# Value products of attention one in three fp32r passes for two head groups, and 21 key products of 500 columns

### Which function is being tuned?

```python
# layer 0, x: 56 x 256, ctx: 1500 x 256, one sequence on a core
k = rmsnorm((ctx @ Wk + bk).reshape(1500, 4, 128))      # and q alike, 16 heads
v = (ctx @ Wv + bv).reshape(1500, 4, 128)
probs = softmax(q @ k.T / sqrt(128) + mask)             # per head, 56 x 1500
x = x + tanh(g_xattn[0]) * ((probs @ v) @ Wo)
x = x + tanh(g_ffn[0]) * ternary_ffn(layernorm(x))
# layer 1
k1, v1 = ctx @ Wk1.T + bk1, ctx @ Wv1.T + bv1           # 1500 x 256 each
x = x + tanh(g_xattn[1]) * layernorm(attention(x, k1, v1))
x = x + tanh(g_ffn[1]) * mixture_of_experts(x)
```

### What was edited?

For head groups 2 and 3 (all pairs but pair 0 of group 2) both operands of the value products are split into a high and a low fp32r part, and each product is three fp32r passes (high x high, low V x high, high V x low) instead of one fp32 product. ScalarE writes the high parts of V (once for a group) and of each pair of probabilities, VectorE subtracts to get the low parts. `heads_out(0)` moves from inside `values(3)` to ahead of it. 21 pairs of 250-column key products of the second layer become one of 500 columns each. The first two blocks of the experts' weights, whose place V's high part and the low probabilities now use, are loaded behind the output projection instead of behind the first projections. ScalarE's order is written out, with each `exp(6)` and `probs_out(2, ...)` turned.

```diff
-DVE_PAIRS = ((2,), (1, 2))
+DVE_PAIRS = ((2,), (1, 2), (), ())
+SPLIT_PAIRS = ((), (), (1, 2, 3, 4, 5), (0, 1, 2, 3, 4, 5))
+WHOLE_KEYS = ((0, 0), (0, 1), (1, 0), (1, 1), (2, 0), (2, 1), (3, 0))
@@ sync
-            sp.wait_ge(k_done, NC)
-            sp.wait_ge(v_done, NC)
-            for b in range(EARLY):
-                load_w1(b)
...
             for k in range(2):
                 sp.dma_start(w2t[:TAIL, k, :], ...).then_inc(tail_in, 16)
+            for b in range(EARLY):
+                load_w1(b)
@@ scalar
-                    act.copy(pT[r % TSETS], probs_columns(r)).then_inc(pt_copied, 1)
+                    act.copy((pT_hi if r in SPLIT_PAIRS[gk] else pT)[r % TSETS], probs_columns(r)).then_inc(pt_copied, 1)
+            def values_high(gk):
+                act.wait_ge(v_copied, NC)
+                act.copy(high_values(gk), values_of(V, gk)).then_inc(v_copied, 1)
...
+            ternary(1)
+            values_high(2)
+            probs_out(1, (0,))
+            exp(4)
+            exp(5)
+            probs_out(1, range(3, PAIRS))
+            weights_abs(2)
+            values_high(3)
+            exp(6)
+            probs_out(2, range(3))
+            exp(7)
+            probs_out(2, range(3, PAIRS))
+            ternary(2)
+            probs_out(NKV - 1, range(PAIRS))
@@ tensor
+                def split_product(r):
+                    if r == SPLIT_PAIRS[gk][0]:
+                        pe.wait_ge(v_low, gk - FIRST_SPLIT + 1)
+                    pe.wait_ge(pt_copied, copies_before(gk, r, False))
+                    hi, lo = pT_hi[r % TSETS], pT_lo[r % TSETS]
+                    v_high, v_rest = v_hi[:CH, gk - FIRST_SPLIT], v_lo[:CH, :, gk * HD:(gk + 1) * HD]
+                    for m, (vv, pp) in enumerate(((v_high, hi), (v_rest, hi), (v_high, lo))):
+                        if m == 2:
+                            wait_copied(r)
+                        for cc in range(2):
+                            c = 2 * r + cc
+                            mm = pe.matmul(ps[6 + gk % 2][:, 0:QG], vv[:, c, :], pp[:, cc, :],
+                                           start=c == 0 and m == 0, stop=c == NC - 1 and m == 2)
+                    return mm
...
                     if r == TSETS - 1 and gk == NKV - 1:
-                        heads_out(0)
                         heads_out(2)
...
             pe.wait_ge(s_masked, UNITS * NSB)
+            heads_out(0)
             values(NKV - 1)
...
-                        for j in range(2):
-                            mm = pe.matmul(ps[6 + i % 2][:, j * PW:(j + 1) * PW], w[:, kc, o * P:(o + 1) * P], t[:, 2 * n + j, kc, :], ...)
+                        js = ((0, 2),) if (i, kc) in WHOLE_KEYS else ((0, 1), (1, 2))
+                        for j0, j1 in js:
+                            mm = pe.matmul(ps[6 + i % 2][:, j0 * PW:j1 * PW], w[:, kc, o * P:(o + 1) * P], t[:, 2 * n + j0:2 * n + j1, kc, :], ...)
@@ vector
+            def probs_low(gk, rs_):
+                for r in rs_:
+                    dve.wait_ge(pt_copied, copies_before(gk, r, False))
+                    dve.tensor_tensor(pT_lo[r % TSETS], probs_columns(r), pT_hi[r % TSETS].bitcast(F32), ALU.subtract).then_inc(pt1_copied, 1)
+            def values_low(gk):
+                dve.wait_ge(v_copied, NC + gk - FIRST_SPLIT + 1)
+                dve.tensor_tensor(values_of(v_lo, gk), values_of(V, gk), high_values(gk).bitcast(F32), ALU.subtract).then_inc(v_low, 1)
...
                 if gk == 3:
                     weight_scales(2, 7, slice(2, 3))
+                    probs_low(2, (1, 2))
                 normalise(2 * gk)
+                if gk == 3:
+                    probs_low(2, (3, 4, 5))
                 normalise(2 * gk + 1)
...
+                if gk == 2:
+                    values_low(2)
                 outputs_out(gk - 1)
-            for r in DVE_PAIRS[1]:
-                probs_out(NKV - 1, r)
+            values_low(3)
+            probs_low(3, (0, 1, 2))
             dve.wait_ge(w_hi, 2 * KC + 1)
             dve.tensor_tensor(wl_lo[:, :, :], ...).then_inc(wl_split, 1)
+            probs_low(3, (3, 4, 5))
```

More of the change, by code:

```diff
@@ L50 @@
 PAIRS = NC // 2
-DVE_PAIRS = ((2,), (1, 2))
+DVE_PAIRS = ((2,), (1, 2), (), ())
+SPLIT_PAIRS = ((), (), (1, 2, 3, 4, 5), (0, 1, 2, 3, 4, 5))
+FIRST_SPLIT = 2
 KV = 2 * NKV * HD
@@ L146, in flamingo_program @@
         V = at("v", KT, [NC, NKV * HD])
+        v_lo = at("v_lo", KT, [NC, NKV * HD], F32R)
         w_dump = at("f_w_magnitudes", KT + (NC - 2) * NKV * HD, [FW], BF16)
@@ L168, in flamingo_program @@
         chi = at("ctx_hi", 2 * W0 + CW, [NP, KC, PW], F32R)
+        v_hi = at("v_hi", 0, [NKV - FIRST_SPLIT, NC, HD], F32R)
+        pT_lo = [at(f"probsT_lo_{n}", (NKV - FIRST_SPLIT) * NC * HD + 2 * n * QG, [2, QG], F32R)[:CH] for n in range(TSETS - 1)]
         wl_raw = at("w1kv_raw", 2 * (W0 + CW), [KC, 2 * H])
@@ L235, in flamingo_program @@
         pT = [at(f"probsT_{n}", 2 * n * QG, [2, QG])[:CH] for n in range(TSETS - 1)]
+        pT_hi = [at(f"probsT_hi_{n}", 2 * n * QG, [2, QG], F32R)[:CH] for n in range(TSETS - 1)]
         p.append(at("p1_last", 0, [2, KC * QR])[:, :, :])
@@ L274, in flamingo_program @@
         pT.append(at("probsT_last", 0, [2, QG])[:CH])
+        pT_hi.append(at("probsT_hi_last", 0, [2, QG], F32R)[:CH])
+        pT_lo.append(sb("probsT_lo_last", [P, 2, QG], F32R)[:CH])
         o1 = at("o1T", 0, [H1 // HR, TP])
@@ L293, in flamingo_program @@
         gsel = sb("gates_of_half", [P, EPH])
-        gT = sb("gatesT", [NE, TP])
+        gT = xn[:NE, 0:TP]
         psum = ctx.enter_context(nc.psum_tensor("psum", [P, 8, 512], F32))
@@ L342, in flamingo_program @@
                 "first_block_copy", "first_block_sum"))
+        v_low = sem("v_lo")
         XC_T, ONES_ROW, BETA_PART, DELTA_T, DELTA_PART = range(1, 6)
@@ L355, in copies_before, with values_of, high_values @@
         def copies_before(gk, r, on_vector):
-            pairs = [(j, i) for j in range(NKV) for i in range(PAIRS) if (i in DVE_PAIRS[j > 0]) == on_vector]
+            pairs = [(j, i) for j in range(NKV) for i in range(PAIRS)
+                     if i in SPLIT_PAIRS[j] or (i in DVE_PAIRS[j]) == on_vector]
             return pairs.index((gk, r)) + 1
+        def values_of(tile, gk):
+            first = 2 * SPLIT_PAIRS[gk][0]
+            return tile[:CH, first:, gk * HD:(gk + 1) * HD]
+        def high_values(gk):
+            return v_hi[:CH, gk - FIRST_SPLIT, 2 * SPLIT_PAIRS[gk][0]:, :]
         def inter_columns(m):
@@ L624, in _ @@
             values_out(NC - 1)
[L625 to L640, removed]
+            probs_out(0, (0,))
+            exp(2)
+            probs_out(0, (1,))
+            exp(3)
+            probs_out(0, range(3, PAIRS))
+            ternary(0)
+            ternary(1)
[12 more added lines that the diff above has]
+            probs_out(NKV - 1, range(PAIRS))
             act.preload_act_table(ACT.Silu)
@@ L854, in wait_copied @@
                 def wait_copied(r):
-                    if r in DVE_PAIRS[gk > 0]:
+                    if r in DVE_PAIRS[gk] or r in SPLIT_PAIRS[gk]:
                         pe.wait_ge(pt1_copied, copies_before(gk, r, True))
@@ L858, in wait_copied @@
                         pe.wait_ge(pt_copied, copies_before(gk, r, False))
+                def split_product(r):
[12 more added lines that the diff above has]
+                    return mm
                 def product(r):
+                    if r in SPLIT_PAIRS[gk]:
+                        return split_product(r)
                     wait_copied(r)
@@ L956, in keys1 @@
                     for m, (t, w) in enumerate(THREE(chi, clo, wl_hi, wl_lo)):
-                        for j in range(2):
-                            mm = pe.matmul(ps[6 + i % 2][:, j * PW:(j + 1) * PW], w[:, kc, o * P:(o + 1) * P], t[:, 2 * n + j, kc, :],
-                                           start=kc == 0 and m == 0 and j == 0, stop=kc == KC - 1 and m == 2, skip_group_check=True)
+                        js = ((0, 2),) if (i, kc) in WHOLE_KEYS else ((0, 1), (1, 2))
+                        for j0, j1 in js:
+                            mm = pe.matmul(ps[6 + i % 2][:, j0 * PW:j1 * PW], w[:, kc, o * P:(o + 1) * P],
+                                           t[:, 2 * n + j0:2 * n + j1, kc, :],
+                                           start=kc == 0 and m == 0 and j0 == 0, stop=kc == KC - 1 and m == 2, skip_group_check=True)
                 if last == KC:
@@ L1332, in probs_out @@
                 dve.tensor_copy(pT[r % TSETS], probs_columns(r)).then_inc(pt1_copied, 1)
+            def probs_low(gk, rs_):
+                for r in rs_:
+                    dve.wait_ge(pt_copied, copies_before(gk, r, False))
+                    dve.tensor_tensor(pT_lo[r % TSETS], probs_columns(r), pT_hi[r % TSETS].bitcast(F32), ALU.subtract
+                                      ).then_inc(pt1_copied, 1)
+            def values_low(gk):
+                dve.wait_ge(v_copied, NC + gk - FIRST_SPLIT + 1)
```

(4 more changed lines are left out.)

### Where does the old version spend its time?

The page is one execution under the profiler, slowest core; times in us unless marked ns, Lnnn a source line. Parts: engine busy times, 40 slices in busy tenths (PEclk is TensorE's granted clock), DMA queues, the critical chain, the costliest instruction groups (busy, mean ns, idle before and its releaser), DMA issues.

```text
span 176.1 us, 4020 instructions; the slowest of 8 cores (174.6 to 176.1 us)
## 1 busy us (share of the span) xinstructions
PE 171.6 (97%) x1640; PEld 139.6 (79%) x1640; DVE 121.9 (69%) x337; ACT 94.2 (53%) x151; POOL 44.9 (25%) x48
## 2 busy tenths in 40 slices
PE   7999999999999999999999999999999999999994
PEld 7778877487877799898999998999999863336993
DVE  0476887879999996957875056785899657699000
ACT  3464456358984699492791515832699704202220
POOL 0006996828970082000210020001220002600000
PEclk9999999999999999999999999999999999999999
DMA  6899999700000393989918979929600059700000
GB/s 164 207 289 323 324 339 248 175 11 2 0 4 0 84 309 92 268 221 303 291 49 227 273 198 352 298 76 201 130 4 4 4 179 291 217 0 4 0 4 15
DMA packets 14388, 27.19 MB, mean 154 GB/s; under 512 B 767, under 2 KB 11441, under 8 KB 13346
## 3 DMA queue, kind: packets, MB, share of 16 engines
q1 hardware_dynamic: 13866, 26.59, 53.0%
q10 hardware_dynamic: 504, 0.35, 1.0%
HBM read 26.88 MB, written 0.06 MB: 153 GB/s over the span
## 4 chain that ended last, share of the span: by engine, by line
PE 96%; DVE 2%; issue 1%; ACT 0%; DVEq 0%
PE psum L761 16%; PE psum L864 11%; PE psum L811 10%; PE psum L1172 6%; PE psum L875 6%; PE psum L943 5%; PE psum L1047 5%; PE psum L958 5%; PE psum L1146 5%; PE psum L825 4%; PE psum L1061 3%; PE psum L773 3%; PE psum L743 3%; PE psum L894 2%; PE psum L784 2%; PE psum L1157 2%
## 5 line engine op out<-in xcount | busy, mean ns | idle before, releaser
L486 POOL TENSOR_TENSOR k_r<-k_var,minus_half 125x4 f32<-125x4 f32 x12 | 14.1, 1175 | 19.7 <-DVE k_var L1272 19.6
L811 PE MATMUL psum<-kT_hi_lo,qT_hi 128*112 128x500 f32 x48 | 16.5, 402 | 0.3 <-issue 0.2
L761 PE MATMUL psum<-w_hi,ctx_hi 128*125 128x512 f32 x40 | 16.7, 417 | 0.0
L1316 DVE CUSTOM_DVE_ANT_0 probs<-psum,mask 112x500 f32<-112x500 f32 x24 | 15.7, 674 | 0.4 <-issue 0.4
L761 PE MATMUL psum<-w_lo,ctx_hi 128*125 128x512 f32 x40 | 15.8, 395 | 0.0
L761 PE MATMUL psum<-w_hi,ctx_lo 128*125 128x512 f32 x40 | 15.8, 394 | 0.0
L582 ACT ACTIVATE k_sq<-k_tok 125x512 f32<-125x512 f32 x12 | 7.6, 633 | 13.1 <-DVE k_tok L1253 13.1
L501 POOL TENSOR_SCALAR f_w_raw<-f_w_raw,w_scale 128x2048 f32<-128x2048 f32 x3 | 6.7, 2239 | 30.3 <-DVE w_scale L1246 30.3
L864 PE MATMUL psum<-probsT,v 125*128 125x224 f32 x64 | 14.3, 357 | 0.0
L620 ACT COPY probsT<-psum 125x448 f32<-125x448 f32 x13 | 6.6, 533 | 13.2 <-PE psum L875 13.2
L614 ACT ACTIVATE probs<-probs,s_neg_max 112x1500 f32<-112x1500 f32 x8 | 12.4, 1547 | 2.3 <-DVE s_neg_max L1321 2.3
(11 more groups left out here) (268 smaller groups left out, 420.7 us busy)
## 6 DMA issues: line engine op xcount, KB each, us to landing
e_w<-in_e_w SPq DMA_DIRECT2D x5, 1024.0 KB, 7.2
e_w<-in_e_w SPq DMA_DIRECT2D x6, 768.0 KB, 13.0
wq<-in_L_Wq SPq DMA_DIRECT2D x1, 2048.0 KB, 15.1
wo<-in_L_Wo SPq DMA_DIRECT2D x4, 512.0 KB, 6.5
e_b<-in_e_b SPq DMA_DIRECT2D x2, 748.0 KB, 7.8
e_w<-in_e_w SPq DMA_DIRECT2D x2, 640.0 KB, 12.1
ctx_raw<-in_ctxT SPq DMA_DIRECT2D x5, 250.0 KB, 8.7
w_raw<-in_w_kv SPq DMA_DIRECT2D x4, 256.0 KB, 5.9
```

The lines of the kernel that those rows point to most:

```text
L486: pool.tensor_tensor(r, kvar[:, c % SLOTS, :], mhalf[:CH, 0:NKV], ALU.pow).then_inc(kr_ready, 1)
L761: mm = pe.matmul(ps[2 * kv + c % 2][:CH, :], t[:, c // PC, kc, c % PC * CH:(c % PC + 1) * CH], w[:, kc, kv * NKV * HD:(kv + 1) * NKV * HD] ...
L811: mm = pe.matmul(ps[m % 3][:TT, 0:SB], qq[:, 2 * u:2 * u + 2, :].rearrange("p h s -> p (h s)"), kT[:, u // 2, part, n * SB:(n + 1) * SB], ...
L1316: dve.tensor_tensor_reduce(out=probs[:TT, u % 4, n * SB:(n + 1) * SB], in0=ps[m % 3][:TT, 0:SB], in1=mask[:TT, n * SB:(n + 1) * SB], scale ...
```

### What were the times without the change?

| | |
|---|---|
| time, median of 3 runs (range) | 178.11 us (177.86 to 178.5) |
| the profiled execution: its own time | 177.99 us |
| its span on the slowest core, and the range over cores | 176.1 us (174.6 to 176.1) |
| TensorE busy | 171.6 us (97%) |
| VectorE / ScalarE / GpSimd busy | 121.9 / 94.2 / 44.9 us |
| granted TensorE clock, every core | 1.0 |
| TensorE's share of the chain that ended last | 96% |

### What did the forecast say?

TensorE, busy 97% of the span, was taken to bound the kernel where the change acts. Products -1.4, merged keys -0.15 and new waits +0.4 sum to -1.15 us, so 177.0 us, range 176.3 to 177.9.

### Did it help?

Run time went up by 1.2%.

| | before | changed |
|---|---|---|
| time, median of 6 runs (range) | 178.07 us (177.75 to 178.5) | 181.21 us (179.04 to 184.38) |
| ratio of comparable runs, 95% interval | | 1.0124 (1.0096 to 1.0151) |
| profiled execution: its own time / span | 177.99 / 176.1 us | 179.04 / 176.9 us |
| its cores, shortest to longest span | 174.6 to 176.1 us | 174.6 to 176.9 us |
| cores over 176.5 us | 0 of 64 (8 runs beside the last experiments) | 15 of 48 (6 runs) |

The change makes the kernel slower by 1.2%; by the medians alone it would be 1.8%. The spread tells more than the median: most cores of the changed kernel end as early as before or earlier, and in each execution one or more end 1 to 7 us behind. The time is that of the last core.

The account below looks back on a forecast made before the run.

Parts of the forecast that it names:

- The delayed expert weights fall into time where the DMA queues have gaps and are needed much later.: Expert weight loads moved behind the output projection: claimed to fall into DMA gaps and be needed much later; no size given.
- The saving of the products: Value products of head groups 2 and 3: 22 products, each 0.317 us instead of 0.382 us, save 1.4 us.
- changes no work: Output product moved ahead of group 3's value products: claimed to change no work, with no term in the sum.
- The merged keys: Key products of the second layer: each merged one saves 7 ns, 21 of them 0.15 us.
- The new waits on VectorE: Value products of groups 2 and 3: TensorE waits for VectorE's subtractions and low parts, 0.4 us in all.
- The strongest way to slower: Split value products: fp32r under 250 columns at a quarter rate adds 17 us (195 us); slower overall given 0.07.

### Why was the prediction wrong?

The prediction was 177.0 us, in a range of 176.3 to 177.9 us, and faster with a chance of 0.77. The kernel took 181.21 us against 178.07 us, ratio of comparable executions 1.0124 (1.0096 to 1.0151).

**The main cause.** The change needs SBUF into which the first two blocks of expert weights had been loaded early, and so it moves that load (2 MB per core) from about 60 us to about 107 us, into a stretch where the DMA engines are already busy (share 0.94 from 104 to 116 us, 0.61 from 116 to 128 us). They then carry data until 130 to 132.6 us, in place of 125 to 127 us. TensorE's instructions come over the same engines, in blocks of 16,384 bytes. The block that is due at about 128.3 us (where it starts on a core that is not held up) came up to 2.4 us late in the traces of the changed kernel, and 4 us late on one core of the kernel before with nothing but the loads moved. TensorE then stands still behind instruction 1,979 of its 3,360 (weight loads and semaphore instructions counted), always the same one, for 0.5 us (slowest core of the changed kernel's profiled execution), 1.7 us (another execution of it) and 3.0 us (that one core with only the loads moved). From the first value product of the second attention to the products behind them, cores of the changed kernel with the block in time took 11.3 to 11.6 us, those with a gap there 12.3 to 13.7 us. It falls on some of eight cores in most executions, and the last core is the time. Shown by removal on two sides: with the moved loads left out, the changed kernel took 177.48 us against 178.05 us (ratio 0.997, 0.9955 to 0.9985); with them kept and the 1.5 MB of bias loads behind them left out, 177.18 us against 177.84 us (0.9965, 0.9952 to 0.9978). Shown by addition: the kernel before with the moved loads alone is slower, 178.91 us against 178.05 us (1.0041, 1.0008 to 1.0074).

**The step that failed** was "The delayed expert weights fall into time where the DMA queues have gaps and are needed much later." Needed later they were: no instruction of the changed kernel waited for them. The gaps were there on the average only (DMA share 0.61 from 116 to 128 us), and 2 MB filled them: the share went to 1.03 there and from 0.02 to 0.33 from 128 to 132 us. What the step missed is a customer of these engines that no semaphore names: TensorE's own instructions, whose late block stopped TensorE for 0.5 to 3.0 us on the cores named above.

The size of the delay explains which cores suffer. From the start of a late block's packet to TensorE's next instruction passed 2.6 us (packet at 130.0 us, going on at 132.6 us), 2.5 us (130.4, 132.9), 2.4 us (132.2, 134.6) and 2.3 us (132.7, 135.0), on four cores of three executions. TensorE runs out of instructions in the middle of the second row of 64 products, at 131.5 us on a core that is not held up, where the packet started at 128.2 us. My estimate from these: 131.5 - 128.2 - 2.5 = 0.8 us of delay make no gap, and every us beyond makes one. The whole loss of such a core is larger than this gap, since the blocks behind come late as well: core 0 of the changed kernel's profiled execution had a gap of 0.5 us and lost 1.3 us in the second attention. The Trainium skill has the path in "Runtime: NRT & Kernel Launch", section "Instruction fetch mechanics": the instruction memory is refilled in blocks of 16 KiB, 256 instructions, over a DMA queue that the sequencer drives itself. Both numbers agree with the traces: packets of 16,384 bytes, and gaps behind instruction 1,979, 2,235, 2,491 and 2,747, each 256 on. It calls the cost of crossing a 16 KiB boundary mostly hidden. That holds for the kernel before, with gaps of 0.4 us at most, and not here, where a boundary cost up to 3.0 us; the measurement decides.

**The saving of the products**, forecast at 1.4 us, was overestimated, in its direction right. I priced a split product (three fp32r passes in place of one fp32 product) at 0.317 us by drawing the fp32r products' times down to 224 columns (0.106 us each). It measured 2.02 / 6 = 0.337 us (0.112 us each, near the 0.117 us at 250 columns), against 0.382 us in fp32. Ten products of head group 2 saved 0.46 us, as the stretch of its value products shows (7.29 to 6.83 us). The twelve of group 3 should have saved 12 x 0.045 = 0.54 us, but their stretch shrank by 0.19 us only: the output projection that moved ahead of it splits one run of 32 instructions (1.90 us) into two of 16 (2 x 1.02 us), and the transposes that now follow it take 1.49 us in place of 1.30 us. So the step that moving the output projection "changes no work" failed too; it costs 0.33 us in changes from one kind of product to another.

**The merged keys** (21 pairs of key products of 250 columns made one of 500 each) gave about 0.1 us for the predicted 0.15 us: the key products of the chain sum to 8.81 us before and 8.71 us after.

**The new waits on VectorE** for the low parts, forecast at 0.4 us, did not come: on no core of the profiled execution does TensorE wait for VectorE between 84 and 128 us.

In sum, a gain of 0.46 + 0.19 + 0.1 = 0.75 us was there, against 1.15 us forecast, and without the jam 0.57 and 0.66 us of it reached the end. That the 177.48 us without the moved loads lie in the predicted range is in part luck, since the products and the moved projection gave less than forecast and the waits that were to cost 0.4 us stayed away. The strongest way to slower that I named, fp32r at a quarter of its rate under 250 columns, is refuted by the 0.112 us.

**Open.** Moving the loads alone costs 0.4%, the whole change 1.2%. The changed kernel comes to the second attention sooner (in the mean of the cores its first value product starts at 129.0 and 128.6 us in two executions, against 129.6 us), while its data end no sooner, and that would put more cores beyond the slack; this fits, but was not tried by itself, and the traces with the loads alone moved do not have fewer late blocks. Why one core's block is late and another's is not, with data under way on both, is open as well. The slowest core of all, 182.5 us at a mean granted clock of 0.991, has no trace. That its loss is a gap plus a lowered clock is argued from the core that stood still for 1.9 us and then had a granted clock of 0.59 from 136 to 140 us, where it issued 94 products in 4 us. The lowered clock is part of the loss in other executions too: of the 80 core times of the changed kernel five have a mean granted clock of 0.990 or 0.991, and four of the five are the last core of their execution.

### What carries over to other kernels?

When a transfer is moved because its place is wanted, do not ask only who waits for its data. Ask when the queues now run empty, and whether an engine goes through many short instructions while they are not: in the trace, an "issue" gap in the middle of a row of products and a late packet on the instruction queue belong together. Count TensorE's instructions up to the gap: a gap that stands at the same count on every core, or 256 from another, is a block of instructions that was missing. Compare all the cores of several runs before explaining a median, since a rare stall on one core of eight is the kernel's time. And price a product at the nearest measured size rather than by a line drawn below it, with 0.14 to 0.19 us for each change between kinds of products, as measured here.

### What did the runs show of the hardware?

- Data of the same core can hold up TensorE's instructions by microseconds. On the worst core (kernel before, loads moved) TensorE issued nothing for 2.98 us, and the block's packet started at 132.7 us, when all but the last data packet had ended. The packet took 1.1 us, as on other cores.
- Instructions run out at fixed places: behind instruction 1,979, 2,235, 2,491 and 2,747 of TensorE, in both kernels. With next to no data on the queues, the boundary at 2,491 still cost 0.3 to 0.4 us on three of eight cores of the kernel before.
- A late block cost time only where instructions are short. With the bias loads left out the block ahead of it still came about 2 us later than before (116.8 to 118.4 against 114.3 to 115.8 us), and no core of that trace has a gap between 84 and 128 us. There TensorE worked mostly through products of about 0.12 us, which is my explanation; in the row where it ran out, 64 products take 0.91 us, 0.014 us each.
- A stall can cost twice. After 1.9 us without instructions one core had a granted clock of 0.59 over the stretch from 136 to 140 us, a mix of the 1.2 and the 2.4 GHz level. After a wait of 2.1 us for VectorE another had 0.57 from 131 to 135 us. But the core that stood for 2.98 us kept 1.00 from 135 to 140 us, so the fall is not sure.
- GpSimd's work holds up the VectorE instruction that is under way beside it. In the run that set the bias tile with GpSimd, a VectorE copy of 256 elements took 4.9 us on three of the four cores compared, and on core 0 it ended at 130.15 us, 0.15 us after GpSimd's memset. On the fourth it took 0.28 us, and the next two VectorE instructions took 5.23 us together. In the kernel before the same copy takes 0.28 us on six cores and 2.3 to 2.4 us on two, where on core 3 it ends 0.15 us after GpSimd's sum of expert weights. By the Trainium skill, "GPSIMD Engine Reference", section "Specifications", the two share their SBUF interfaces and contend with some of VectorE's instructions; the trace agrees with that.
- The output projection's weights were late by 0.5 us on one core of the changed kernel, and by 0.6 and 0.8 us on two cores of it without the moved loads: with TensorE sooner there, this load may be the next one to be short.
